# A four-layer graph network: edge masks and 0/1 matrices kept for later layers, softmax steps regrouped

**Profiler page.** The page is one execution under the profiler, slowest core; times in us unless marked ns, Lnnn a source line. Parts: engine busy times, 40 slices in busy tenths (PEclk is TensorE's granted clock), DMA queues, the critical chain, the costliest instruction groups (busy, mean ns, idle before and its releaser), DMA issues. The chain is left out here.

```text
span 5253.4 us, 92503 instructions
## 1 busy us (share of the span) xinstructions
PE 4759.6 (91%) x22307; PEld 3673.2 (70%) x22356; DVE 3938.6 (75%) x13675; ACT 2788.8 (53%) x6264; POOL 2227.9 (42%) x2267
## 2 busy tenths in 40 slices
PE   5999997789999999998888888888789999788888
PEld 3666654478888888886677777777556665677776
DVE  5777779978888888886499999999945555566666
ACT  1878875545555555554366565666511111455555
POOL 4555532265555555553455555555265554000000
PEclk8999995589999999999799999999899999899999
DMA  5777769834444444443466666666455554767675
GB/s 142 221 223 224 222 206 306 275 105 131 131 134 131 131 134 132 130 133 117 137 185 193 184 194 184 192 194 183 131 169 163 164 163 139 213 206 217 203 219 159
DMA packets 864002, 921.99 MB, mean 176 GB/s; under 512 B 104707, under 2 KB 820026, under 8 KB 863660
## 3 DMA queue, kind: packets, MB, share of 16 engines
q1 hardware_dynamic: 447188, 420.18, 27.7%
q10 hardware_dynamic: 333688, 318.57, 17.9%
q0 software_dynamic: 82784, 179.41, 11.7%
HBM read 632.08 MB, written 337.88 MB: 185 GB/s over the span
## 5 line engine op out<-in xcount | busy, mean ns | idle before, releaser
L1165 POOL DMA_INDIRECT nodes_near_rows<-hh_d,source_row x392 | 396.8, 1012 | 592.0 <-DVE nodes_weighted L1338 515.8
L565 POOL DMA_INDIRECT layer_xg<-in_x,edge_rows x392 | 386.5, 986 | 339.9 <-PE layer_t_ps L602 220.6
L836 POOL DMA_INDIRECT nodes_near_rows<-x_d,nodes_cur x392 | 426.4, 1088 | 235.8 <-POOL nodes_cur L831 171.2
L1481 POOL DMA_INDIRECT edges_xg<-x_d,edge_rows x392 | 371.4, 947 | 258.6 <-PE edges_x_ps L1507 176.2
L466 ACT ACTIVATE nodes_x<-nodes_outer_rows,nodes_outer_shift,nodes_outer_rstd 128x256 f32<-128x256 f32 x784 | 426.0, 594 | 12.6 <-issue 7.1
L1723 PE MATMUL nodes_agg<-w_s,nodes_xT 128*128 128x256 f32 x1568 | 414.4, 388 | 1.3 <-ACT nodes_xT L1740 1.3
L844 POOL TENSOR_TENSOR nodes_xb<-nodes_xin,row_L_gnn_b 128x512 f32<-128x512 f32 x196 | 248.2, 1266 | 380.2 <-DVE nodes_inner_rows L870 380.0
L949 PE MATMUL nodes_h_ps<-w_h,nodes_x2T 128*128 128x272 f32 x1568 | 392.2, 393 | 6.7 <-ACT nodes_x2T L1026 6.7
L1536 ACT ACTIVATE edges_xT<-edges_x_ps 128x512 f32<-128x512 f32 x196 | 117.1, 597 | 526.0 <-PE edges_x_ps L1507 526.0
L959 PE MATMUL nodes_hid_ps<-nodes_zT,w_a 128*128 128x256 f32 x1568 | 372.3, 380 | 0.7 <-ACT nodes_zT L1035 0.7
L635 PE MATMUL layer_agg<-layer_msg,layer_hot 128*128 128x264 f32 x784 | 313.1, 539 | 65.7 <-issue 65.7
(11 more groups left out here) (218 smaller groups left out, 12589.0 us busy)
## 6 DMA issues: line engine op xcount, KB each, us to landing
nodes_xin<-x_d SPq DMA_DIRECT2D x588, 256.0 KB, 3.0
x_d<-nodes_x ACTq DMA_DIRECT2D x392, 256.0 KB, 2.4
layer_msg<-msg_d SPq DMA_DIRECT2D x392, 132.0 KB, 3.7
hh_d<-nodes_hh ACTq DMA_DIRECT2D x196, 264.0 KB, 2.4
nodes_msg<-msg_d SPq DMA_DIRECT2D x392, 132.0 KB, 3.5
x_d<-layer_y ACTq DMA_DIRECT2D x196, 256.0 KB, 3.9
nodes_hin<-hh_d SPq DMA_DIRECT2D x196, 256.0 KB, 3.9
out<-nodes_y ACTq DMA_DIRECT2D x195, 256.0 KB, 3.2
```

Source lines behind the costliest of these rows:

```text
L565: gp.indirect_dma_start(out=xg[:, c % 8, k, :], out_offset=None, in_=x, in_offset=bass.IndirectOffsetOnAxis(ap=edge_rows[:, c, k:k + 1], a ...
L836: gp.indirect_dma_start(out=near_rows[:, r, h, :], out_offset=None, in_=x1_d, in_offset=bass.IndirectOffsetOnAxis(ap=cur[:, r, h:h + 1], a ...
L1165: gp.indirect_dma_start(out=near_rows[:, u % NR, h, :], out_offset=None, in_=hh_d, in_offset=bass.IndirectOffsetOnAxis(ap=source_row[:, 2 ...
L1481: gp.indirect_dma_start(out=xg[:, c % 8, k, :], out_offset=None, in_=x3_d, in_offset=bass.IndirectOffsetOnAxis(ap=edge_rows[:, c, k:k + 1] ...
```

**Old kernel.**

| what | value |
|---|---|
| time, median of 3 | 5241.77 us (5236.48 to 5249.33) |
| profiled execution, its own time | 5255.12 us |
| span of that execution | 5253.4 us |
| TensorE busy | 4759.6 us (91%) |
| TensorE weight load busy | 3673.2 us (70%) |
| VectorE busy | 3938.6 us (75%) |
| ScalarE busy | 2788.8 us (53%) |
| GpSimd busy | 2227.9 us (42%) |
| GpSimd, the add of `L1_gnn_b2` to `xin` in `nodes1` (L844, 196 times) | 248.2 us busy, 1266 ns each |
| DMA | 921.99 MB, mean 176 GB/s |

**Computes.**

```python
# layer 1
agg = segment_sum(h[src], dst)
z = relu(((1 + eps) * h + agg) @ W1 + b1) @ W2 + b2
out1 = relu(layernorm(z + h) * gamma + beta)
# layer 2 (self loops are appended to the edges)
h = (x @ W).reshape(n, H, C)
e = a_src[src] + a_dst[dst]
e = where(e > 0, e, 0.2 * e)
ex = exp(e - segment_max(e, dst)[dst])
alpha = ex / segment_sum(ex, dst)[dst]
y = segment_sum(h[src] * alpha, dst) + bias + x
out2 = layernorm(y) * ln_w + ln_b
# layer 3
k_j, v_j, q_i = k[src] + e, v[src] + e, q[dst]
alpha = softmax over the edges of each dst of sum(q_i * k_j) / sqrt(C)
out3 = segment_sum(v_j * alpha, dst) + x @ Ws + bs
```

**Patch.**

- Layer 0 loads all windows and makes the masks of all 25 groups (`go_on`, `fresh`, bfloat16), kept for layers 2 and 3.
- `nodes1` stores each `hot` to memory (128 KB a unit) and `nodes2` loads it. GpSimd adds `ln_b` to x2 in `nodes1`; the bias of layer 2 has `ln_b` subtracted.
- In `nodes2` the two terms of a score are summed by TensorE into PSUM and stay there through maximum, exponential and share; x2 is added to `own` by GpSimd, and no longer by a matmul with `ident`. The steps of the softmax stand between the unit's other work. Edge attributes are handled 12 steps later than the gathers.
- In `nodes3` the softmax steps are spread over lags 8 to 15, the weighting is two steps ahead of its matmul, and its rings are longer.

```diff
-BIG = 1.0e30
+BIG = 2.0 ** 100
...
+    hot_d = dram("hot_d", [UNITS, P, 2 * P])
...
+    go_on = keep("go_on", [P, GROUPS_OF_UNITS, P + 2], BF16)
+    fresh = keep("fresh", [P, GROUPS_OF_UNITS, P + 2], BF16)
...
+    def marked(eng, sem):
+
+        count = [0]
+
+        def mark(ins):
+            count[0] += 1
+            ins.then_inc(sem, 1)
+
+        def settle():
+            eng.wait_ge(sem, count[0])
+        return mark, settle
...
+        MASKS = U0 + 6
...
+                sp.wait_ge(lists_out, 16)
+                for h in range(H):
+                    sp.dma_start(pairs[h * 2 * GU:(h + 1) * 2 * GU, 0:WHOLE, :],
+                                 windows[0:WHOLE * 2 * GU, :].rearrange("(g w) x -> w g x", w=2 * GU)).then_inc(pairs_in, 16)
+                    sp.dma_start(pairs[h * REST:(h + 1) * REST, WHOLE, :], windows[WHOLE * 2 * GU:TILES, :]).then_inc(pairs_in, 16)
...
+                link(nc.vector.memset(go_on[:, :, :], 0.0))
+
+                def masks(of, g):
+
+                    if g == 0:
+                        ve.wait_ge(pairs_in, 2 * H * 16)
+                    target = pairs[of, g, :].rearrange("p (e w) -> p e w", w=2)
+                    link(nc.vector.tensor_tensor(go_on[of, g, 1:P], target[:, 1:P, 1], target[:, 0:P - 1, 1], ALU.is_equal))
+                    nc.vector.tensor_scalar(fresh[of, g, :], go_on[of, g, :], BIG, -BIG, ALU.mult, ALU.add)
...
+                    if MASKS <= s < MASKS + WHOLE:
+                        masks(slice(0, P), s - MASKS)
+                    if s == MASKS + WHOLE:
+                        masks(slice(0, REST * H), WHOLE)
...
+                    u = at(3)
+                    if u:
+                        sp.wait_ge(hot_ready, num(u) + 1)
+                        sp.dma_start(hot_d[bass.ds(num(u), 1), :, :].rearrange("u p w -> p (u w)"),
+                                     hot[:, ring(u, 4), :, :].rearrange("p h w -> p (h w)")).then_inc(hot_out[ring(u, 4)], 16)
...
+                    u = at(11)
+                    if u:
+                        gp.wait_ge(outer["normed"], num(u) + 1)
+                        if had(u, 4):
+                            gp.wait_ge(x2_out[ring(u, 4)], turn(u, 4) * 16)
+                        gp.tensor_tensor(x2b[:, ring(u, 4), :, :], x2[:, ring(u, 4), :, :], both(rows["L2_gnn_ln_b"]), ALU.add)\
+                          .then_inc(x2_biased, 1)
...
-                        act.wait_ge(outer["normed"], num(u) + 1)
-                        act.dma_start(unit_rows(x2_d, u), x2[:, ring(u, 4), :, :]).then_inc(x2_out[ring(u, 4)], 16)
...
+                        act.wait_ge(x2_biased, num(u) + 1)
+                        act.dma_start(unit_rows(x2_d, u), x2b[:, ring(u, 4), :, :]).then_inc(x2_out[ring(u, 4)], 16)
...
-    def group_masks(ve, t, g, link):
-
-        n = of_group(g) * H
-        ve.wait_ge(t[f"pairs_in{g % 2}"], (g // 2 + 1) * H * 16)
-        if g == 0:
-            ve.wait_ge(t["edges_set"], 1)
-        link(nc.vector.tensor_copy(t["target"][0:n, :], t["pairs"][0:n, g % 2, :, 1]))
-        ve.sem_inc(t["cast"], 1)
-        link(nc.vector.tensor_tensor(t["keep"][0:n, 1:P], t["target"][0:n, 1:P], t["target"][0:n, 0:P - 1], ALU.is_equal))
-        link(nc.vector.tensor_scalar(t["join"][0:n, :], t["keep"][0:n, :], BIG, -BIG, ALU.mult, ALU.add))
...
+    def top_run(g, n, run, of_edges):
+
+        return nc.vector.tensor_tensor_scan(run, fresh[0:n, g, 0:P], of_edges, -BIG, ALU.add, ALU.max)
+
+    def back_over(g, n, to, run):
+
+        return nc.vector.tensor_tensor_scan(to[:, ::-1], fresh[0:n, g, 1:P + 1][:, ::-1], run[:, ::-1], -BIG, ALU.add, ALU.max)
...
+        return nc.vector.tensor_tensor_scan(run, go_on[0:n, g, 0:P], of_edges, 0.0, ALU.mult, ALU.add)
...
+                        gp.wait_ge(own_done, u + 1)
+                        gp.wait_ge(x_in[u % XR], u // XR * 16 + 16)
+                        gp.tensor_tensor(own[:, u % WR, :, :], own[:, u % WR, :, :], xin[:, u % XR, :, :], ALU.add).then_inc(based, 1)
...
+                            sp.wait_ge(inner["filled"], u - HOT + 1)
+                        sp.dma_start(hot[:, u % HOT, :, :].rearrange("p h w -> p (h w)"), hot_d[u, :, :]).then_inc(hot_in[u % HOT], 16)
...
+                        for k, first in enumerate((near_score[:, 0:n], att_edge[:, g % 2, 0, 0:n])):
+                            nc.tensor.matmul(score_ps[0:n, k * P:(k + 1) * P], first, ident[:, :], start=True, stop=False)
+                            last = nc.tensor.matmul(score_ps[0:n, k * P:(k + 1) * P], att_edge[:, g % 2, 1, 0:n], ident[:, :], start=False, stop=True)
+                        last.then_inc(score_summed, 1)
...
-                            nc.tensor.matmul(cols, ident[:, :], xin[:, u % HR, h, :], start=False, stop=False)
...
-                            last = nc.vector.tensor_scalar(hot[:, u % 18, h, :], iota[:, :], target_rel[:, 2 * u + h:2 * u + h + 1], None,
-                                                           ALU.is_equal)
...
+                        mark(nc.vector.tensor_tensor(score_ps[0:n, 0:2 * P], fifth[0:n, :, :].rearrange("p k e -> p (k e)"),
+                                                     score_ps[0:n, 0:2 * P], ALU.max))
...
+                        mark(sum_run(g, n, score_ps[0:n, 2 * P:3 * P], score_ps[0:n, 0:P]))
...
+                        nc.vector.tensor_tensor(share[0:n, 0, :], score_ps[0:n, 0:P], total[0:n, :], ALU.mult)
+                        mark(nc.vector.tensor_tensor(score_ps[0:n, P:2 * P], score_ps[0:n, P:2 * P], total[0:n, :], ALU.mult))
...
+                        nc.vector.scalar_tensor_tensor(share[0:n, 1, :], score_ps[0:n, P:2 * P], -1.0, fresh[0:n, g, 0:P],
+                                                       ALU.add, ALU.mult).then_inc(share_ready, 1)
...
+                            nc.scalar.activation(head_columns(near_score, n).rearrange("p (u w) h -> p u w h", w=2),
+                                                 near_rows[:, u0 % NR:u0 % NR + n // 2, :, D:D + H], ACT.Copy).then_inc(near_all, 1)
...
+                        nc.scalar.activation(fifth[0:n, :, :].rearrange("p k e -> p (k e)"), score_ps[0:n, 0:2 * P], ACT.Copy, scale=0.2)\
+                            .then_inc(fifth_ready, 1)
...
+                        nc.scalar.activation(score_ps[0:n, 0:2 * P], score_ps[0:n, 0:2 * P], ACT.Exp).then_inc(exped, 1)
...
-        MR, XR = 16, 8
+        MR, XR, WR = 24, 8, 6
...
+                    group = group_at(at)
+                    u = at(20)
...
+                    u = at(15)
...
                     u = at(16)
                     if u is not None:
-                        norm_shift(ve, ln, (None, 8, u))
-                    u = at(15)
+                        of_tiles = head_columns(share_ps, of_group(u // GU))
+                        ve.wait_ge(share_turned, u // GU + 1)
+                        if u >= WR:
+                            ve.wait_ge(summed, u - WR + 1)
+                        nc.vector.tensor_tensor(by_head(weighted[:, u % WR, :, :]), by_head(msg[:, u % MR, :, 0:D]),
+                                                over_head(of_tiles[:, 2 * u % (2 * GU):2 * u % (2 * GU) + 2, :]), ALU.mult).then_inc(weighed, 1)
+                    g = group(10)
+                    if g is not None:
+                        n = of_group(g) * H
+                        ve.wait_ge(score_turned, g + 1)
+                        mark(top_run(g, n, run[0:n, :], score_ps[0:n, 0:P]))
+                    g = group(12)
+                    if g is not None:
+                        n = of_group(g) * H
+                        ve.wait_ge(exped, g + 1)
+                        mark(sum_run(g, n, run[0:n, :], grown[0:n, :]))
+                    g = group(13)
+                    if g is not None:
+                        n = of_group(g) * H
+                        settle()
+                        mark(nc.vector.reciprocal(total[0:n, :], total[0:n, :]))
+                    g = group(14)
+                    if g is not None:
+                        n = of_group(g) * H
+                        settle()
+                        if g:
+                            ve.wait_ge(share_turned, g)
+                        nc.vector.tensor_tensor(share[0:n, :], grown[0:n, :], total[0:n, :], ALU.mult).then_inc(share_ready, 1)
...
+                    u = at(19)
...
+                    g = group(10)
+                    if g is not None:
+                        n = of_group(g) * H
+                        settle()
+                        mark(back_over(g, n, top[0:n, :], run[0:n, :]))
+                    g = group(11)
+                    if g is not None:
+                        n = of_group(g) * H
+                        settle()
+                        nc.vector.tensor_tensor(less[0:n, :], score_ps[0:n, 0:P], top[0:n, :], ALU.subtract).then_inc(less_ready, 1)
+                    g = group(12)
+                    if g is not None:
+                        n = of_group(g) * H
```

(101 more changed lines are left out.)

430 lines of the change are left out of this document (211 added, 219 removed).

**Effect.** New time over old: 0.9533, so faster.

The changed kernel takes 4999.34 us (median of 4 runs, 4996.37 to 5001.69), the kernel before 5245.53 us in the same comparison: ratio 0.9533, 95% interval 0.9516 to 0.9549. The profiled execution has a span of 4996.6 us, 256.8 us less than before.

What follows compares the result with a forecast made beforehand. VectorE was taken to bound layer 2's nodes, TensorE to pace layer 3's and layer 1's nodes. Sum: 5242 - 150 - 70 + 20 = about 5042 us; predicted 5045 us, with 8 chances in 10 for 4975 to 5135.

Steps and rivals of the forecast that it cites:

- Layer 2's nodes: Layer 2's nodes: 190 us of work leaves VectorE, of which 150 us were counted as time won.
- the one that named the bound: Layer 2's nodes: VectorE is the bound, busy 1030.15 of 1140 us; TensorE, 996.50, does not take over.
- the two matmuls: Layer 2's nodes: TensorE loses two matmuls a unit that add x2, so it does not become the bound; no gain counted.
- The stage's start: Layer 2's nodes: start and end were taken as included in the 1140 us; no separate gain was given for the start.
- The 0/1 matrices: Layer 2's nodes: taking these matrices off VectorE removes 126.6 us in 1080, about 130 us of its work over the stage.
- Masks, scores and shares: Layer 2's nodes: masks, score additions and most of the share multiplication leave VectorE, 60 us with the new maximum counted against it.
- Spreading the softmax steps in layer 2: Layer 2's nodes: no term of the sum was given to spreading these steps.
- Layer 3's nodes: Layer 3's nodes: TensorE paces, busy 686.71 of 804 us; spreading the softmax steps saves 70 us.
- both waits of TensorE would go: Layer 3's nodes: nearly all of TensorE's waits go, 57.4 us for the weighting and about 24 us for the scores.
- Layer 0: Layer 0: the 25 masks and the window loads ahead of its x loads cost about 12 us.
- Layer 1's nodes: Layer 1's nodes: GpSimd gets about 248 us of adds, but TensorE, busy 1431.12 of 1490 us, still paces; 8 us allowed.

**Why the prediction was right, and where a step of it was not.**

The prediction said 5045 us (4975 to 5135) and faster; 4999.34 us was measured, 246 us less than before where about 197 were forecast. The direction and the range hold. The sum behind them does not hold in its parts, and it was luck that its errors partly cancelled.

**Layer 2's nodes: 150 us forecast, 226 measured. The step that failed is the one that named the bound.** It took VectorE as the bound, from 1030.15 us busy in a stretch of 1140, and TensorE, 996.50, as an engine that would not take over. The stage is in truth 1346 us long, from 2471 to 3817 us, with VectorE busy 1171.16 and TensorE 1138.00: two engines about equally loaded, each of which binds in some units. Its time falls into three parts. Until the first weighting of gathered rows it went from 77.6 to 46.6 us, after the start of the last one from 25.4 to 21.6, and between them from 1243.0 to 1051.8 us. Four kernels, of which two have two more matmuls a unit than the other two, give the corners for the whole kernel and for that middle part:

| | with two matmuls a unit for x2, or for zeros | without them |
|---|---|---|
| all else as before | 5248 us, middle part 1243.0 us | 5249 us, middle part 1239.8 us (x2 left out of the sum) |
| all else as changed | 5121 us, middle part 1170.7 us | 4999 us, middle part 1051.8 us |

The other stages' changes, about -30 us in sum, are in the lower row too. In the stage as a whole the corners are 1346, 1343, 1238 and 1120 us. So the main cause is joint: about half of the 246 us, 118 in this stage, came from taking two matmuls a unit off TensorE, and it came only together with the rest of the change; in the kernel before, the same relief gave 3 us. The rest of the stage's change alone gave 108 us, 72 of them in the middle part, where VectorE's relief lies, and 36 at the start and the end. The prediction listed the two matmuls only as the reason why TensorE would not stand in the way and counted 0 for them. That in the kernel before it was VectorE alone that held them worthless is argued, not shown: TensorE's granted clock fell there from a mean of 0.89 to 0.84 as well.

**The stage's start: nothing forecast, 31 us measured.** The stretch that the prediction read as "start and end included" began 69 us after the stage did. With the edge attributes' products moved twelve units back, the first group's scores are made earlier (VectorE took them up 49 us after the stage's start before, 32 us now). No run moved this part alone.

**The 0/1 matrices: 130 us forecast.** Made on VectorE again in the changed kernel, they cost 22 us (5020.99 us). Their busy time of 141 us before was no sure price: put back, they made VectorE only 54 us busier, and the stage 17 us longer. Nor was a compare's mean of 423 ns in the middle of that stage its usual time: 353 of the 392 compares took about 280 ns on average, and the 39 that ran beside an add of GpSimd took 1552 ns. This term was mis-sized by a factor of six, and the 122 us of the matmuls stood in for it; two errors cancelled.

**Masks, scores and shares: 60 us forecast.** With matrices, matmuls and the bunched order all put back, the kernel takes 5143.99 us and the stage 1263 us, 83 less than before the change, of which 48 lie in the middle part; VectorE's instructions for a group fell from 7.88 to 4.93 us. This term had about the right size.

**Spreading the softmax steps in layer 2: nothing forecast.** Put back into one block they cost 34 us (5033.51 us).

**Layer 3's nodes: 70 us forecast, 50 measured.** The step that failed in part was that both waits of TensorE would go. The one for the scores went (24.6 us to 6.6, without the start). The one for the weighting stayed, 45.0 of 57.4 us: TensorE may not write the next group's shares while VectorE's last weighting of the group reads that PSUM bank, and the new lags, 15 and 16, leave the two in the same step as the old ones, 12 and 13, did. With the share copied to SBUF by ScalarE the wait is gone and the stage takes 685 us instead of 737. TensorE's busy time in the stage also fell by 21 us (674.96 to 653.46) for the same 3578 matmuls, at a granted clock of 0.97 instead of 0.96. So of the 50 us about 30 are shorter waits and 21 a shorter busy time, which the prediction had not counted.

**Layer 0: 12 us forecast, 19 measured.** The first store of its output is 18.6 us later (153.8 us instead of 135.2), so all of it arises at the start. With the window loads sent later, and the masks made later, 12 us came back.

**Layer 1's nodes: 8 us forecast, 1 measured.** GpSimd has 255 us more of work and VectorE's busy time rose by 239 us, from 1126.27 to 1365.58 of 1411. TensorE, busy 1383.50, still sets the pace. The step was right and had less room than it seemed: VectorE has 45 us left.

**What to carry to other kernels.**

A stage in which two engines are busy for the same share can have either as its bound, in turn: look at windows of one unit's length before pricing the relief of one of them, and price both together. Where work comes every eighth unit, ask of the seven others what sets their length, and of the eighth whom it holds up; here TensorE's granted clock was at the lower level for some microseconds around each such hold. A larger lag on both sides of a buffer that exists once does not take the wait away; the buffer must be copied or doubled. Cut the stretches at the first and last instruction of a stage, since a stretch cut by eye had 206 us too little and hid a start from which 31 us were won. And before an instruction's mean time is taken as its price, look at its shortest and median time: a few long ones can make the mean.

**What was not expected of the hardware.**

**An add on GpSimd slows instructions of VectorE with two SBUF inputs.** In layer 1's nodes VectorE's program did not change but for the ring of `hot` and its waits. Its group for the scaling by gamma, before and after the add of `ln_b` came to GpSimd, and that add's row of the page:

```profile
...
L886 DVE SCALAR_TENSOR_TENSOR nodes_scaled<-nodes_inner_rows,nodes_inner_moments,row_L_gnn_gamma 128x256 f32<-128x256 f32 x392 | 171.5, 477 | 0.0
...
```

```profile
...
L941 DVE SCALAR_TENSOR_TENSOR nodes_scaled<-nodes_inner_rows,nodes_inner_moments,row_L_gnn_gamma 128x256 f32<-128x256 f32 x392 | 300.8, 806 | 0.0
...
```

```profile
...
L899 POOL TENSOR_TENSOR nodes_x2b<-nodes_x,row_L_gnn_ln_b 128x512 f32<-128x512 f32 x196 | 265.8, 1356 | 142.0 <-DMA x_d<-nodes_x2b 131.4
...
```

The scaling goes from 477 to 806 ns and the next such instruction (`affine`) from 466 to 786 ns, while the group that reads PSUM for one of its inputs stays (`z`, 747 and 741 ns). The trace shows which ones are slow. After the change 177 of the 392 scalings take over 600 ns, 1211 ns on average, and the others 472 ns; before, one did. Each of those 177 runs beside an add of GpSimd, the older one (of `b2`) or the new one. Not every overlap slows: before, 188 scalings ran beside the older add for up to 0.2 us and stayed short. The instruction that makes `outer_rows`, with two SBUF inputs too, stayed at 692 ns, but only 5 of its 196 ran beside an add at all. The Trainium skill, "SBUF — State Buffer", section "Who interferes with whom", says that a VectorE instruction with two SBUF inputs contends with a GpSimd instruction that reads SBUF. The trace agrees.

The same explains layer 2's share multiplication of 1845 ns. Its shortest, median and longest time, in ns, in the kernel before:

```profile
...
L1390 DVE TENSOR_TENSOR nodes_share<-nodes_grown,nodes_total x25: 416/1916/1922, 2539.9 to 3766.3; 128x256 f32<-128x256 f32 x24, 64x256 f32<-64x256 f32 x1
...
```

In 21 of the 25 an add of GpSimd started about 0.35 us after the multiplication; these took 1911 to 1922 ns. The 4 that ran beside no add took 416 to 425 ns, and the subtraction of that shape with one input in PSUM took 424 ns. So it was the add beside it that made this instruction long, and after the change neither of the two that replace it, each with one input in PSUM, took over 291 ns. No run moved the add away.

**A hold costs twice.** Right after TensorE stood idle for some microseconds it ran 15 matmuls in 5 us at a granted clock of 0.50, the 1.2 GHz level, where 30 to 36 is the rule at 1.00. The Trainium skill, "TensorE: Matmul & The Clock Gate", section "HAM oscillation — how this bites in real kernels", tells of a kernel that falls back to the lower clock in each round because TensorE waits between short bursts of work. The trace agrees: between the first and the last weighting the clock fell 45 times before the change, twice in most groups, and 25 times after it, once a group. In the kernel before without x2's two matmuls it fell 61 times (mean clock 0.84 instead of 0.89 in the stage) although nothing but TensorE's work became less.
